# 56 constant TensorE products removed behind the first chunk's tokens

**Trace summary.** One profiled execution on the slowest core, in us unless ns is written; L12 is line 12 of the kernel. 1 busy time (PEld: TensorE's weight loads), 2 busy tenths in 40 slices (PEclk: granted clock), 3 DMA queues, 4 the chain that ended last, 5 costly groups with the idle time before them and its releaser, 6 DMA issues.

```text
span 385.7 us, 6255 instructions; the slowest of 8 cores (382.8 to 385.7 us)
## 1 busy us (share of the span) xinstructions
PE 337.5 (88%) x2426; PEld 284.6 (74%) x2426; DVE 235.0 (61%) x536; ACT 199.8 (52%) x352; POOL 102.8 (27%) x135
## 2 busy tenths in 40 slices
PE   0774999459999999867999999999999999999991
PEld 0774988437888788755788888888887788888880
DVE  4999978998995895549765786434427630030015
ACT  1533797986594465553790284931162463264323
POOL 9800000400000000004650045351231864525410
PEclk9999987966999999969899999999999999999997
DMA  7987257595000000001342016340330365532001
GB/s 133 328 264 212 67 161 238 154 275 203 3 2 2 1 1 2 5 2 56 107 130 90 2 39 178 111 134 30 110 109 0 110 195 158 164 110 82 2 0 54
DMA packets 11375, 38.80 MB, mean 101 GB/s; under 512 B 1360, under 2 KB 1872, under 8 KB 11344
## 3 DMA queue, kind: packets, MB, share of 16 engines
q0 software_dynamic: 6048, 22.02, 19.6%
q1 hardware_dynamic: 4720, 16.06, 13.7%
q10 hardware_dynamic: 576, 0.29, 0.5%
HBM read 37.33 MB, written 1.05 MB: 99 GB/s over the span
## 4 chain that ended last, share of the span: by engine, by line
PE 71%; DVE 8%; issue 2%; ACT 1%; DVEq 0%; ACTq 0%
PE wide L2009 47%; PE bank L2009 24%; DVE tz L1175 1%; DVE e L1499 1%; DVE pw L1174 1%; DVE pw L1204 0%; DVE hres L1664 0%; DVE e L1493 0%; DVE sw L1452 0%; DVE aw L1477 0%; ACT rs L603 0%; ACT rs L605 0%; DVE pw L1203 0%; ACT rw L709 0%; ACT e L696 0%
## 5 line engine op out<-in xcount | busy, mean ns | idle before, releaser
L505 POOL TENSOR_TENSOR G<-gt,G 128x512 fp32r<-128x512 f32 x32 | 41.9, 1308 | 136.5 <-DVE G L1603 117.9
L2009 PE MATMUL wide<-G,ring 128*128 128x512 f32 x256 | 61.8, 397 | 0.0
L2009 PE MATMUL wide<-H,ring 128*128 128x512 f32 x256 | 61.7, 397 | 0.0
L2009 PEld LDWEIGHTS wide<-H,ring 128*128 128x128 f32 x256 | 48.1, 188 | 10.1
L2009 PEld LDWEIGHTS wide<-G,ring 128*128 128x128 f32 x256 | 48.0, 188 | 10.2 <-DVE gt L1598 0.2
L2009 PE MATMUL wide<-hx,ring 128*128 128x512 f32 x128 | 34.8, 431 | 5.3 <-DVE hx L1591 4.4
L560 ACT ACTIVATE st<-st 128x1024 uint16<-128x1024 uint16 x22 | 29.4, 1346 | 19.2 <-DMA st<-w_ffn 19.2
L514 POOL DMA_DIRECT2D ring<-w_ffn x40 | 22.7, 575 | 53.7 <-PE wide L2009 53.3
L2009 PEld LDWEIGHTS wide<-hx,ring 128*128 128x128 f32 x128 | 26.1, 209 | 13.1 <-ACT xw L614 4.7
L2009 PE MATMUL bank<-xn,wcs 128*128 128x256 f32 x128 | 31.5, 379 | 0.0
L800 ACT ACTIVATE G<-wide,prm 128x512 fp32r<-128x512 f32 x16 | 11.0, 690 | 39.4 <-PE wide L2009 39.4
(11 more groups left out here) (259 smaller groups left out, 592.6 us busy)
## 6 DMA issues: line engine op xcount, KB each, us to landing
ring<-w_ffn POOLq DMA_DIRECT2D x40, 512.0 KB, 3.8
st<-w_ffn SPq DMA_DIRECT2D x22, 512.0 KB, 5.9
wcs<-w_cs SPq DMA_DIRECT2D x1, 2048.0 KB, 18.5
W<-w_ffn POOLq DMA_DIRECT2D x2, 512.0 KB, 7.9
out<-hres SPq DMA_DIRECT2D x4, 256.0 KB, 2.1
W_tm<-w_tm SPq DMA_DIRECT2D x1, 768.0 KB, 11.5
cin<-c_in SPq DMA_DIRECT2D x1, 516.0 KB, 7.6
bm<-b_ri ACTq DMA_DIRECT2D x1, 129.0 KB, 7.7
```

Of the source, the lines that this page charges most:

```text
L505: eng.tensor_tensor(split_to(u, i, 1), gt[:, i % 2, 0:width(u)], split_to(u, i, 0), ALU.subtract).then_inc(*ffn_pool.step(f"l{i}"))
L2009: return eng.matmul(out_, w, x, start=start, stop=stop, **kws)
```

**Timings so far.**

| | before |
|---|---|
| median of 3 runs | 387.12 us (386.9 to 406.8) |
| the profiled execution, its own time | 387.42 us |
| its span on the slowest core (core 0) | 385.7 us |
| spans of the 8 cores | 382.8 to 385.7 us |
| mean granted TensorE clock of the cores | 0.926 to 0.957 |
| TensorE matmul busy (core 0) | 337.5 us, 88% |
| VectorE busy | 235.0 us, 61% |
| ScalarE busy | 199.8 us, 52% |
| chain that ended last, by engine | PE 71%, DVE 8%, issue 2%, ACT 1% |

**Reference program.**

```python
h = tok(log_dt, inv_A_real, A_imag, B_ri, x, 256)   # state-space kernel: 2 Re sum_n (C B)_n dA_n^l, per channel
h = layernorm(h + attn(h))                          # post-norm
h = layernorm(h + ffn(h))                           # five ternary matmuls, 256 -> 1024 -> 1024 -> 1024 -> 256

def attn(x):
    kvr = layernorm(x, g1, b1) @ W_tm               # 256 -> 768
    k, v, r = mixes of kvr with x_prev;  y = wkv(time_decay, time_first, k, v)   # recurrence in time
    x = x + sigmoid(r) * y
    kk = layernorm(x, g2, b2) @ W_cm;  vv = relu(mix(kk, xp))**2 @ W_cp
    return x + sigmoid(rr) * vv
```

**Modification.** The function `warm()` and its call in TensorE's opening are removed. The semaphore `tables_near`, on which it waited, is still raised by VectorE; nobody waits on it any more. Nothing else differs.

```diff
-            def warm():
-
-                eng.wait_ge(tables_near, 1)
-                ones = mean_w[:].bitcast(BF16)
-                for _ in range(56):
-                    mm(bank[S_A][:, 0:2 * P], ones[:, 0:P], ones, True, True)
-
             def opening():
...
                 o_mean()
                 s4_tok(0, 1)
-                warm()
                 a_mean(0, 0)
                 o_var()
```

**After the run.** The edit hardly moved the run time (+0.19%).

| | before | after |
|---|---|---|
| median of 15 runs | 387.23 us | 388.10 us |
| ratio of after to before, 95% interval | | 1.0019 (1.0011 to 1.0026) |
| the profiled execution, its own time | 387.42 us | 387.35 us |
| span of the slowest core | 385.7 us (core 0) | 385.5 us (core 4) |
| mean span of the 8 cores | 384.3 us | 384.9 us |

The kernel became slower by 0.19%, 0.7 us: small, but outside the uncertainty.

What follows compares the result with a forecast made beforehand. TensorE was not taken to set the pace here; ScalarE's weight work capped the gain. Terms: -0.6 + 1.0 - 1.4 (-1.0 us), or -0.6 + 1.0 plus up to 1.4 (+1.8 us); predicted 387.6 us, 8 in 10 between 385.8 and 389.8.

Steps and rivals of the forecast that it cites:

- the step on the clock's recovery: Eight key products at 59.91 us: early recovery gives back 1.4 us at most; a longer low stretch costs up to 1.4.
- The mean may start 4.4 us earlier: Chunk 0's mean on TensorE: about 4.4 us earlier, but its reader, ScalarE's squares, can move up only 0.64 us idle.
- The fall comes earlier: TensorE's clock without the products: some 6 us idle brings the fall to 1.2 GHz at about 50 to 54 us.
- The 24 products take 1.0 us more: First token's small products, 3.76 us from 54.27: wholly at the low level, 24 x 200 ns, 4.8 us.
- Nothing multiplies behind 66 us: After 66 us the chain runs through VectorE's work to 87 us, so earlier gains or losses do not multiply.
- The way to 396 us: Clock low from 49 to 68 us: 10.1 us less 0.8 waited; slower by over 2% had chance 0.03.

Runs made afterwards that it cites:

- one gap filled: Against the kernel before: the 56 products gone, 26 made instead in TensorE's idle stretch ahead of chunk 0's variance; 388.60 us, ratio 1.0010 (0.9994 to 1.0026).

**Why the prediction was right, and which terms were off.**

The forecast was 387.6 us, 385.8 to 389.8; measured were 388.1 us and a ratio of 1.0019 (1.0011 to 1.0026). Its mechanism, a clock that falls earlier and lengthens the first token's products, was the one that the runs showed; the size of that term and the step on the clock's recovery were off. That the number came within 0.5 us is partly luck: it lay between two ways of the recovery of which the first profile showed neither, and the term that was too small was offset by a wait that the forecast did not count. The main cause: without the products TensorE stood idle ahead of chunk 0's variance (3.1 us on six cores), the granted clock fell from 1.00 to 0.50 (2.4 to 1.2 GHz) at 49 to 53 us instead of 55 to 58 on all but one core, and the first token's 24 small products ran at the low level, 5.25 us on seven of eight cores where 2.81 is the time at the high level. With the constant products put into the idle stretches instead, 35 of them, and the mean as early as in the changed kernel, it took 386.56 us, 0.9984 of before (0.9972 to 0.9996), while the changed kernel beside it took 387.50, 1.0017 of before.

- *The mean may start 4.4 us earlier, but only 0.6 us reaches its readers, as ScalarE is busy with weight work.* Right. The mean started 4.1 us earlier (12.68 to 8.58 us after the first tokens, on the mean of the cores), and VectorE's input to the first token's products came 0.5 us earlier.
- *The fall comes earlier, at about 50 to 54 us.* Right: in the profile after it came on six cores at 49 to 52 us. Cores 3 and 7 fell at 45, during the mean and behind 1.7 to 2.1 us of idle time ahead of it, rose again at 48 to 49, and fell once more at 52 and 55. On core 4 the granted clock was 1.00 up to 49 us and 0.50 from 50 us on, around an idle stretch from 47.4 to 50.5 us. The Trainium skill, "TensorE: Matmul & The Clock Gate", Part 1, has a gate set the engine's rate by how busy it has been recently, between full and half. The two levels on core 4, on either side of its idle 3.1 us, agree.
- *The 24 products take 1.0 us more.* This term was too small. It was reckoned from the slowest core of before alone, whose 24 products, 3.76 us, already lay half in the low stretch, and from 200 ns for one at the low level. At the high level they take 2.81 us, on six of eight cores of before, and at the low one 5.25 (219 ns each). So it was 1.5 us more on core 0's own figure and 2.4 on most cores (1.9 on the mean of all eight), of which about 1.0 went into time that TensorE had waited for VectorE's xn (0.96 us on core 4); the key products came 1.3 us later behind rr, on the mean.
- *Either the recovery moves up and gives back 1.4 us, or the low stretch grows longer and takes up to 1.4 more.* Neither in the first profile: the level rose at 59 to 63 us before and at 60 to 63 after, and the eight key products took 3.03 us before and 2.97 after on the mean. In a second profile of the changed kernel it rose at 62 to 63 us on all cores and the key products took 3.52 us, so 0.5 of the possible 1.4 us was lost there. An early recovery, which was to give back 1.4 us, came in neither; with one profile of the kernel before, it stays open which of the two is the rule.
- *Nothing multiplies behind 66 us.* Right: from VectorE's scan, which reads the key products near 63 us, to the end of the span it took 321.6 us before and 321.2 after.

The sum with measured terms: 0.5 us won ahead of rr, 1.2 us lost between rr and the scan (VectorE's wait there rose from 0.48 to 1.72 us), 0.7 us net, and 0.19% of 387.2 us is 0.7 us. The second profile of the changed kernel has 1.0 us net, so the agreement is no closer than 0.3 us.

The other explanation, that the earlier mean upset the order of the engines, fell by two runs. The kernel with the gaps filled, above, has the early mean and is faster than before. And with the products gone and the mean held back to its old place the kernel took 390.91 us, 1.0054 of before (1.0035 to 1.0073), and not the time of before. There the mean itself ran at the low level, 3.78 us instead of 1.89. The way to 396 us that the forecast priced, low from 49 to 68 us with all of TensorE's work on the path, did not occur: the level was back by 63 us, the mean had run earlier and its reader did not wait for it, and the variance, 2.07 us at the low level instead of 1.03 on core 4, took up time in which TensorE had waited 0.84 us for VectorE.

What stays open: how few products would do. With 28 left in the old place the level fell as if there were none, although TensorE was idle ahead of the variance for only 1.9 to 2.4 us. That kernel's time (1.0060 of before) can't be set against the others, as TensorE also stopped for 0.60 to 1.29 us among the first feed-forward products, near 168 us, for which the profile shows no wait. Whether this stop follows from the number of instructions ahead of it was not tried. How much the rest of the kernel adds by chance is open too: from VectorE's scan behind the key products (near 63 us) to the end the profiles of the other kernels took 320.7 (both gaps filled) to 322.5 us (one gap filled), where before took 321.6.

**What to carry to other kernels.**

Products that compute nothing can pay on an engine that does not set the pace, if a short piece of its work behind them is on the path and would otherwise run at half rate; price them as that piece at either level, less the waits that it can hide in, and not as their own duration (the 56 took 6.3 us here, and without them the kernel took 0.7 us more). They belong into the idle stretch itself: 35 in the two gaps did more than 56 ahead of the real work, and 28 ahead of it did not keep the level up. Before a term is taken from a row, look at the same row on all cores, since one core's duration may already be a mixture of both levels.

**What the runs showed of the hardware that was not expected.**

- The granted clock at the same instruction differs between cores of one execution. In the profile after, the 24 products took 5.25 us on seven cores and 3.03 on the eighth, which had fallen at 45 us and was high again at 49. In a second profile of the same kernel three cores did so.
- In the kernel before, the level fell at 55 to 58 us, during the first token's 24 products (4 columns each) or up to 1.8 us behind them, though TensorE had been busy since 36 us but for some 0.8 us ahead of these products and 1.0 us behind them. With the two gaps ahead of these products filled, it did not fall there at all on three of eight cores.
- Leaving out 28 products at 43 us went with a stop of up to 1.29 us without a visible wait near 168 us on all eight cores. The kernels before and after have none there, but near 70 us every kernel has such a stop on every core, of 0.57 to 2.21 us.
